# Moving the first attention layer's value projection behind the first scores on TensorE

## Chip, cores and metric

The kernel runs on one core of a Trainium2 chip. The metric is the device time of one execution in microseconds (us): the median of several executions.

## The reference

64 images of 3 x 96 x 96 are cut into 36 patches each and projected to 128 channels, and 128 text tokens per image are appended: N = 164 tokens per image. Two attention layers with 8 heads of 16 channels follow, then a mixture of 64 experts with two experts per token. The change is in the first attention layer:

```python
qkv = x @ Wqkv.T + bqkv
qkv = qkv.reshape(b, n, 3, NUM_HEADS, HEAD_DIM)
qkv = jnp.transpose(qkv, (2, 0, 3, 1, 4))
q, k, v = (qkv[0], qkv[1], qkv[2])
q = _rope(q, n, HEAD_DIM)
k = _rope(k, n, HEAD_DIM)
attn = jnp.einsum('bhqd,bhkd->bhqk', q, k) * SCALE
attn = jax.nn.softmax(attn, axis=-1)
out = jnp.einsum('bhqk,bhkd->bhqd', attn, v)
out = jnp.transpose(out, (0, 2, 1, 3)).reshape(b, n, c)
return out @ Wproj.T + bproj
```

The rotation `_rope` mixes neighbouring channels of a query or a key with a cosine and a sine. The second attention layer is the same without it. Values are not rotated in either.

## The kernel before

The program has three parts: patches (to about 180 us of the span), attention and routing of all images (to about 1850 us), and the experts with the final sums. Only the second part is touched. It is a loop over pairs of images. Each image p (0 or 1 of its pair) goes through layer a = 0 and a = 1, and each layer has a light stage (normalized rows turned, projections, maxima of the scores) and a heavy stage (scores, exponentials, weighted sums). `schedule` puts them into half steps: in each, the light stage of one image stands beside the heavy stage of the other. An iteration of the loop has four half steps: light (image 1, layer 0) with heavy (0, 0), light (0, 1) with heavy (1, 0), light (1, 1) with heavy (0, 1), and light (0, 0) of the next pair with heavy (1, 1). Each engine has its own `half`, which writes its instructions in a fixed order; semaphores join the engines.

The eight banks of the PSUM memory are split: image p has banks 4p to 4p + 3, one region `R[p]` for all its stages. A bank has 512 columns; N = 164 and 2N = 328.

In a half step with a light image in layer 0 TensorE turns the rows (L558) and computes the first scores of the heavy image (L572, from `scores`), the output projection of the layer before (L660), and then `project`: four products of queries and keys into banks 0 and 1 (L582), two products of values into columns 2N to 2N + H of the same banks (L585), one signal on `qkv_ps` for all six. `project_partners` (L604) adds the same queries and keys with neighbouring channels exchanged, into banks 2 and 3, and signals again. Two more groups of scores follow (L572), then the products for the maxima (`max_scores`, L626: the first group waits for `qkb_ready`, the second for `v_ready0`, since it overwrites banks 0 and 1), the last scores, two more groups for the maxima, each waiting for a maximum of VectorE (`max_done`), and the weighted sums (L645, waiting for `exp_done`). L653 are products whose result nobody reads.

VectorE rotates: `rotate(p, n, 0)` waits for the first signal and multiplies banks 0 and 1 with the table (L1351), `rotate(p, n, 1)` does it with banks 2 and 3, and `rotated` adds both (L1359) and signals `qkb_ready`. GpSimd adds the same two in full precision (L1101). After the statistics of another image (L1235) come four maxima (L1260).

ScalarE copies the turned rows (L852), does the four exponentials of the heavy image (L846), and after the first of them copies the values out of banks 0 and 1 (`copy_values`, L870), with these waits in `half`:

```python
if heavy:
    exponentials(hp, ha, hn, 0, 0)
if more:
    act.wait_ge(rope_step[lp], lnum * 2 + 1)
    copy_values(lp, 0, v_ready0)
if heavy:
    exponentials(hp, ha, hn, 0, 1)
```

So the copy waits for the first rotation. At the end of the half step ScalarE spreads the keys (`spread_keys`, L881), which the next heavy stage's scores wait for. `qkv_ps` rises by 5 per image, two in layer 0 and three in layer 1, and every wait on it counts in fives.

Of the kernel before, what the change touches and what calls it, by code (L numbers as in the profile page):

```python
# [28 lines left out]
N = IMG + TXT  # L29
H = 128  # L30
HALF = N // 2
# [26 lines left out]
def program(nc, x, txt, w_tok, b_tok, ln_g, ln_b, moves, ident_d, tri, rope, w_qk0, b_qk0, w_v0, b_v0,  # L58
            w_o0, w_qk1, one_row, w_v1, w_o1, g1, be1, g2, be2, w_r, w1, b1, w2, b2, out):
    with ExitStack() as ctx:  # L60
# [11 lines left out]
        ps = ctx.enter_context(nc.psum_tensor("ps", [128, 8, 512], F32))  # L72
# [271 lines left out]
        def bank(p, b, rows, c0, c1):  # L344
            return ps[0:rows, 4 * p + b, c0:c1]
# [151 lines left out]
        def _(pe):  # L497
# [79 lines left out]
            def project(p, a, n):  # L577

                pe.wait_ge(xT_ready[p], c2(n, a))
                if a == 0:  # L580
                    for g in range(4):
                        pe.matmul(bank(p, g // 2, 128, (g % 2) * N, (g % 2 + 1) * N), wqk0[:, g, :], imT[p][:, :],  # L582
                                  start=True, stop=True)
                    for t in range(2):
                        ins = pe.matmul(bank(p, t, HALF, 2 * N, 2 * N + H), imT[p][:, t * HALF:(t + 1) * HALF], wv0[:, :],  # L585
                                        start=True, stop=True)
                    ins.then_inc(qkv_ps[p], 1)
                else:
                    for b, g0 in ((3, 2), (0, 0)):
                        for g in range(2):  # L590
                            ins = pe.matmul(bank(p, b, 128, g * N, (g + 1) * N), wqk1[:, g0 + g, :], xhT[p][:, :],  # L591
                                            start=True, stop=True)
                        ins.then_inc(qkv_ps[p], 1)
                    for t in range(2):
                        ins = pe.matmul(bank(p, 1, HALF, t * H, (t + 1) * H), xhT[p][:, t * HALF:(t + 1) * HALF], wv1[:, :],
                                        start=True, stop=True)
                    ins.then_inc(qkv_ps[p], 1)

            def project_partners(p, n):

                if not first(n):
                    pe.wait_ge(h_ready[p], c2(n - 1, 1))
                for g in range(4, 8):
                    ins = pe.matmul(bank(p, g // 2, 128, (g % 2) * N, (g % 2 + 1) * N), wqk0[:, g, :],  # L604
                                    imT[p][:, :], start=True, stop=True)
                ins.then_inc(qkv_ps[p], 1)

            def max_scores(p, a, n, s, i):
# [77 lines left out]
            def half(light, heavy, more=True):  # L686
# [41 lines left out]
                else:  # L728
# [9 lines left out]
                        project_partners(lp, lnum)  # L738
                    if heavy:
                        scores(hp, ha, hn, 0, 1)  # L740
                        scores(hp, ha, hn, 1, 0)
                    if more:
                        for i in range(2):
# [69 lines left out]
        def _(act):  # L813
# [50 lines left out]
                               ACT.Identity).then_inc(lg_ready[p], 1)  # L864

            def copy_values(p, a, done):
                v = ps[0:HALF, 4 * p:4 * p + 2, 2 * N:2 * N + H]
                if a == 1:
                    v = bank(p, 1, HALF, 0, 2 * H).rearrange("p (t c) -> p t c", t=2)
                act.activation(va[p][:, :, :, 0:HD], v.rearrange("p t (h d) -> p t h d", d=HD), ACT.Identity).then_inc(done[p], 1)  # L870
# [13 lines left out]
            def half(light, heavy, more=True):  # L884
# [6 lines left out]
                if la == 1:  # L891
# [3 lines left out]
                    copy_turned(lp, 1, lnum)  # L895
                    if heavy:
                        exponentials(hp, ha, hn, 1, 0)
                    act.wait_ge(qkv_ps[lp], lnum * 5 + 4)
                    act.activation(qkb[lp][:, 0:2, :], bank(lp, 0, 128, 0, 2 * N).rearrange("p (g n) -> p g n", g=2),
                                   ACT.Identity).then_inc(qkb_ready[lp], 1)  # L900
                    act.activation(qk[lp][:, 0:2, :], bank(lp, 0, 128, 0, 2 * N), ACT.Identity).then_inc(qk_copied[lp], 1)
                    act.wait_ge(qkv_ps[lp], lnum * 5 + 5)
                    copy_values(lp, 1, v_ready1)
                    if heavy:
                        exponentials(hp, ha, hn, 1, 1)
# [12 lines left out]
                else:  # L918
                    if more:
                        copy_turned(lp, 0, lnum)  # L920
                    if heavy:
                        exponentials(hp, ha, hn, 0, 0)
                    if more:
                        act.wait_ge(rope_step[lp], lnum * 2 + 1)
                        copy_values(lp, 0, v_ready0)
                    if heavy:
                        exponentials(hp, ha, hn, 0, 1)
                        exponentials(hp, ha, hn, 1, 0)
                        exponentials(hp, ha, hn, 1, 1)
                    if later and ha == 1:  # L930
# [219 lines left out]
        def _(dve):  # L1150
# [196 lines left out]

            def rotate(p, n, m):

                dve.wait_ge(qkv_ps[p], n * 5 + (m + 1))  # L1350
                dve.tensor_tensor(rt[p][:, 4 * m:4 * m + 4, :].rearrange("p (b g) n -> p b (g n)", b=2),  # L1351
                                  R[p][:, 2 * m:2 * m + 2, 0:2 * N],
                                  ropet[:, 4 * m:4 * m + 4, :].rearrange("p (b g) n -> p b (g n)", b=2), ALU.mult
                                  ).then_inc(rope_step[p], 1)
# [5 lines left out]

            def copy_keys(p, n):

                dve.wait_ge(qkv_ps[p], n * 5 + 3)
                k = bank(p, 3, 128, 0, 2 * N).rearrange("p (g n) -> p g n", g=2)
                dve.tensor_copy(qkb[p][:, 2:4, :], k).then_inc(k_step[p], 1)
                dve.tensor_scalar(qk[p][:, 2:4, :], k, onerow[:, 0:1], None, ALU.add).then_inc(k_step[p], 1)
# [276 lines left out]
```

## Time and profile before

| | |
|---|---|
| median of 3 runs | 2471.61 us |
| lowest, highest | 2465.34, 2471.98 us |
| the profiled execution's own time | 2470.29 us |
| its span in the trace | 2468.1 us |
| busy share PE, DVE, ACT, POOL | 85%, 69%, 45%, 62% |

PE is TensorE's products and PEld its weight loads, which overlap them; DVE is VectorE, ACT is ScalarE, POOL is GpSimd. Products are pipelined and their ends are modelled, so their rows overlap a little. An fp32 product stands in the trace as two records, a bf16 product as one. The chain that ended last is followed back from the last instruction, at each step to what released it or to the instruction before it on its engine; its rows don't overlap. A bracket behind a row gives how long the engine was idle before it, and what ended that.

### The profile page before, as it was taken

How to read it: one execution, taken by the hardware profiler on the slowest of the kernel's cores; microseconds unless marked ns; L12 is line 12 of the kernel's file. 1: busy time of each engine (PE TensorE's matmuls, PEld its weight loads, DVE VectorE, ACT ScalarE, POOL GpSimd, SP SyncE). 2: the span in 40 equal slices, each digit the busy share in tenths (PEclk: the TensorE clock that was granted, in tenths of full speed). 3: DMA queues.
4: the chain of work that ended last, by engine and by line, in shares of the span. 5: the costliest groups of instructions: out<-in, count | busy, mean ns of one | idle time of the engine just before them, and what ended most of it. 6: DMA issues, size and time to landing. Idle time of an engine off the chain costs nothing.

```text
span 2468.1 us, 64704 instructions
## 1 busy us (share of the span) xinstructions
PE 2105.5 (85%) x19438; PEld 1773.7 (72%) x19439; DVE 1708.1 (69%) x4664; ACT 1100.2 (45%) x2605; POOL 1527.7 (62%) x1963
## 2 busy tenths in 40 slices
PE   4438999999999999999999999999976999999950
PEld 3326777777777777777777777777765888899950
DVE  3336778777787777877788777887765545555558
ACT  0004445544545445454555545555443545555520
POOL 0233676776767767777677776777764666666640
PEclk9669999999999999999999999999997999999985
DMA  6892000000000000000000000000015565411136
GB/s 168 202 192 57 15 15 17 18 17 12 13 15 16 18 13 13 12 13 15 10 11 10 12 15 9 10 11 12 15 32 169 155 189 152 136 37 31 31 82 195
DMA packets 182305, 133.69 MB, mean 54 GB/s; under 512 B 42986, under 2 KB 161413, under 8 KB 182276
## 3 DMA queue, kind: packets, MB, share of 16 engines
q10 hardware_dynamic: 89760, 62.00, 10.4%
q1 hardware_dynamic: 55908, 59.26, 8.0%
q0 software_dynamic: 36608, 12.07, 2.6%
q8 instruction: 15, 0.25, 0.0%
q14 instruction: 14, 0.11, 0.0%
HBM read 79.67 MB, written 68.51 MB: 60 GB/s over the span
## 4 chain that ended last, share of the span: by engine, by line
PE 55%; DVE 14%; issue 10%; ACT 8%; POOL 4%; DMA 3%; SPq 3%; DVEq 1%; ACTq 1%; POOLq 0%
PE ps L572 17%; PE ps L798 6%; PE ps L645 5%; PE ps L805 4%; PE ps L582 3%; PE ps L604 3%; PE ps L591 3%; ACT big L846 3%; PE ps L653 3%; PE ps L660 2%; PE ps L626 2%; ACT wide L881 2%; DMA big<-slots_x 2%; POOL rs L1047 2%; PE ps L558 1%
## 5 line engine op out<-in xcount | busy, mean ns | idle before, releaser
L572 PE MATMUL ps<-qm,wide 128*82 128x164 f32 x4096 | 658.4, 306 | 17.1 <-ACT wide L881 13.3
L572 PEld LDWEIGHTS ps<-qm,wide 128*82 128x82 f32 x4096 | 553.0, 152 | 41.6 <-ACT wide L881 18.3
L846 ACT ACTIVATE big<-ps 82x656 f32<-82x656 f32 x512 | 365.2, 713 | 443.0 <-PE ps L572 438.5
L1260 DVE TENSOR_REDUCE mx<-ps 82x4 f32<-82x656 f32 x512 | 407.2, 832 | 41.5 <-PE ps L626 36.9
L1082 POOL DMA_INDIRECT slots_x<-x,scu x256 | 366.9, 1433 | 101.0 <-issue 101.0
L1134 POOL DMA_INDIRECT choice_y<-big,eu x228 | 270.7, 1187 | 175.5 <-issue 78.4
L966 ACT ACTIVATE big<-ps,b1c 128x128 f32<-128x128 f32 x912 | 261.0, 368 | 237.1 <-PE ps L798 165.6
L1101 POOL TENSOR_TENSOR qk<-wide 128x656 f32<-128x656 f32 x64 | 143.6, 2244 | 201.7 <-DVE wide L1351 201.7
L798 PE MATMUL ps<-big,wide 128*128 128x128 f32 x1824 | 252.9, 282 | 17.3 <-ACT big L966 13.6
L805 PE MATMUL ps<-wide,big 128*128 x1824 | 249.4, 280 | 0.3
L798 PEld LDWEIGHTS ps<-big,wide 128*128 128x128 f32 x1824 | 227.6, 192 | 28.4 <-ACT big L966 23.2
L1506 DVE COPY wide<-wide 128x512 f32 x228 | 143.7, 630 | 149.9 <-issue 84.8
L881 ACT ACTIVATE wide<-qk 32x328 f32<-32x328 f32 x512 | 241.2, 471 | 9.4 <-POOL qk L1101 4.1
L805 PEld LDWEIGHTS ps<-wide,big 128*128 128x128 f32 x1824 | 221.2, 191 | 8.9 <-issue 3.5
L645 PE MATMUL ps<-big,va 82*32 82x164 f32 x4096 | 183.0, 307 | 15.1 <-ACT big L846 9.1
L1351 DVE TENSOR_TENSOR wide<-ps,ropet 128x656 f32<-128x656 f32 x128 | 107.7, 842 | 96.4 <-PE ps L585 77.9
L626 PE MATMUL ps<-qkb 16*82 16x164 bf16 x2048 | 150.3, 246 | 23.0 <-DVE qkb L1359 1.8
L660 PE MATMUL ps<-wo,oT 128*82 128x128 f32 x1024 | 137.6, 277 | 36.6 <-DVE oT L1379 36.6
L626 PEld LDWEIGHTS ps<-qkb 16*82 16x82 bf16 x2048 | 69.7, 110 | 114.7 <-issue 55.6
L645 PEld LDWEIGHTS ps<-big,va 82*32 82x32 f32 x4096 | 113.2, 109 | 53.0 <-ACT big L846 39.0
L660 PEld LDWEIGHTS ps<-wo,oT 128*82 128x82 f32 x1024 | 114.5, 152 | 48.7 <-DVE oT L1379 46.3
L653 PE MATMUL ps<-zeros,ident 128*128 128x512 bf16 x416 | 144.2, 384 | 0.0
(182 smaller groups left out, 3438.3 us busy)
## 6 DMA issues: line engine op xcount, KB each, us to landing
wide<-in_w SPq DMA_DIRECT2D x128, 256.0 KB
slots_x<-zeros ACTq DMA_DIRECT2D x4, 5289.0 KB, 50.9
big<-slots_x ACTq DMA_DIRECT2D x228, 64.5 KB
choice_y<-zeros ACTq DMA_DIRECT2D x32, 328.0 KB
store<-in_x SPq DMA_DIRECT2D x64, 108.0 KB
big<-choice_y ACTq DMA_DIRECT2D x16, 320.0 KB
wide<-choice_y ACTq DMA_DIRECT2D x16, 320.0 KB
slots_x<-x,scu POOLq DMA_INDIRECT x256, 3.9
```

Source lines behind the costliest of these rows:

```text
L572: ins = pe.matmul(bank(p, j, HALF, g * N, (g + 1) * N), keys[p][:, j, g, s * HALF:(s + 1) * HALF], qm[p][:, g, :], start=True, stop=True)
L626: ins = pe.matmul(bank(p, j, HALF, g * N, (g + 1) * N), qkb[p][r:r + HD, g, s * HALF:(s + 1) * HALF], qkb[p][r:r + HD, 2 + g, :], start=Tr ...
L645: ins = pe.matmul(ps[32 * j:32 * j + 32, 4 * p, g * N:(g + 1) * N], va[p][:, s, 4 * g + j, :], pT[p][:, s, 2 * j + g, :], start=(s == 0), ...
L660: ins = pe.matmul(bank(p, 2, HALF, t * H, (t + 1) * H), oT[p][:, g, t * HALF:(t + 1) * HALF], (wo0 if a == 0 else wo1)[:, g, :], start=(g ...
L798: pe.matmul(ps[:, 2 + f, 0:128], w1c[p % 2][:, f * 128:(f + 1) * 128], eT[p % 2][:, :], start=True, stop=True).then_inc(h_ps, 1)
L805: ins = pe.matmul(ps[:, 6 + p % 2, 0:128], hT[p % 2][:, f, :], wring[:, bass.ds(b, 1), F + f * H:F + (f + 1) * H].rearrange("p o h -> p (o ...
L846: act.activation(pT[p][:, s, 4 * half:4 * half + 4, :].rearrange("p (b g) n -> p b (g n)", b=2), R[p][0:HALF, 2 * half:2 * half + 2, 0:2 * ...
L881: ins = act.activation(keys[p][32 * j:32 * j + 32, j, :, :], qk[p][32 * j:32 * j + 32, 2:4, :], ACT.Identity)
L966: act.activation(hT[p % 2][:, f, :], ps[:, 2 + f, 0:128], ACT.Gelu_apprx_tanh, bias=b1c[:, bass.ds(look[0], 1), f]).then_inc(gelu_done, 1)
L1082: pool.indirect_dma_start(slots_x[0:SLOTS, :], bass.IndirectOffsetOnAxis(ap=scu[p][:, t, k:k + 1], axis=0), x2[p][:, t, k, :], None, bound ...
L1134: pool.indirect_dma_start(choice_y[:, :], bass.IndirectOffsetOnAxis(ap=eu[p][:, 0:1], axis=0), ey[p][:, :], None, bounds_check=CHOICES - 1 ...
L1260: dve.tensor_reduce(mx[p][:, s, :].rearrange("p (g j r) -> p j g r", g=2, j=4)[:, b:b + 2, :, HD], R[p][0:HALF, b:b + 2, 0:2 * N].rearrang ...
```

## The change

The values of layer 0 leave `project`, so queries and keys signal alone. A new `project_values` waits for the first rotation and writes the values into columns 0 to H of banks 0 and 1. It stands on TensorE behind the first half's second group of scores. On ScalarE the copy of the values moves behind the second exponentials and waits for the values' own signal, the third on `qkv_ps` for this image; this counter now rises by 6 per image.

```diff
--- before.py
+++ after.py
@@ -579,10 +579,7 @@
                 pe.wait_ge(xT_ready[p], c2(n, a))
                 if a == 0:
                     for g in range(4):
-                        pe.matmul(bank(p, g // 2, 128, (g % 2) * N, (g % 2 + 1) * N), wqk0[:, g, :], imT[p][:, :],
-                                  start=True, stop=True)
-                    for t in range(2):
-                        ins = pe.matmul(bank(p, t, HALF, 2 * N, 2 * N + H), imT[p][:, t * HALF:(t + 1) * HALF], wv0[:, :],
+                        ins = pe.matmul(bank(p, g // 2, 128, (g % 2) * N, (g % 2 + 1) * N), wqk0[:, g, :], imT[p][:, :],
                                         start=True, stop=True)
                     ins.then_inc(qkv_ps[p], 1)
                 else:
@@ -603,6 +600,14 @@
                 for g in range(4, 8):
                     ins = pe.matmul(bank(p, g // 2, 128, (g % 2) * N, (g % 2 + 1) * N), wqk0[:, g, :],
                                     imT[p][:, :], start=True, stop=True)
+                ins.then_inc(qkv_ps[p], 1)
+
+            def project_values(p, n):
+
+                pe.wait_ge(rope_step[p], n * 2 + 1)
+                for t in range(2):
+                    ins = pe.matmul(bank(p, t, HALF, 0, H), imT[p][:, t * HALF:(t + 1) * HALF], wv0[:, :],
+                                    start=True, stop=True)
                 ins.then_inc(qkv_ps[p], 1)
 
             def max_scores(p, a, n, s, i):
@@ -738,6 +743,9 @@
                         project_partners(lp, lnum)
                     if heavy:
                         scores(hp, ha, hn, 0, 1)
+                    if more:
+                        project_values(lp, lnum)
+                    if heavy:
                         scores(hp, ha, hn, 1, 0)
                     if more:
                         for i in range(2):
@@ -864,7 +872,7 @@
                                ACT.Identity).then_inc(lg_ready[p], 1)
 
             def copy_values(p, a, done):
-                v = ps[0:HALF, 4 * p:4 * p + 2, 2 * N:2 * N + H]
+                v = ps[0:HALF, 4 * p:4 * p + 2, 0:H]
                 if a == 1:
                     v = bank(p, 1, HALF, 0, 2 * H).rearrange("p (t c) -> p t c", t=2)
                 act.activation(va[p][:, :, :, 0:HD], v.rearrange("p t (h d) -> p t h d", d=HD), ACT.Identity).then_inc(done[p], 1)
@@ -895,11 +903,11 @@
                     copy_turned(lp, 1, lnum)
                     if heavy:
                         exponentials(hp, ha, hn, 1, 0)
-                    act.wait_ge(qkv_ps[lp], lnum * 5 + 4)
+                    act.wait_ge(qkv_ps[lp], lnum * 6 + 5)
                     act.activation(qkb[lp][:, 0:2, :], bank(lp, 0, 128, 0, 2 * N).rearrange("p (g n) -> p g n", g=2),
                                    ACT.Identity).then_inc(qkb_ready[lp], 1)
                     act.activation(qk[lp][:, 0:2, :], bank(lp, 0, 128, 0, 2 * N), ACT.Identity).then_inc(qk_copied[lp], 1)
-                    act.wait_ge(qkv_ps[lp], lnum * 5 + 5)
+                    act.wait_ge(qkv_ps[lp], lnum * 6 + 6)
                     copy_values(lp, 1, v_ready1)
                     if heavy:
                         exponentials(hp, ha, hn, 1, 1)
@@ -920,11 +928,12 @@
                         copy_turned(lp, 0, lnum)
                     if heavy:
                         exponentials(hp, ha, hn, 0, 0)
+                    if heavy:
+                        exponentials(hp, ha, hn, 0, 1)
                     if more:
-                        act.wait_ge(rope_step[lp], lnum * 2 + 1)
+                        act.wait_ge(qkv_ps[lp], lnum * 6 + 3)
                         copy_values(lp, 0, v_ready0)
                     if heavy:
-                        exponentials(hp, ha, hn, 0, 1)
                         exponentials(hp, ha, hn, 1, 0)
                         exponentials(hp, ha, hn, 1, 1)
                     if later and ha == 1:
@@ -1347,7 +1356,7 @@
 
             def rotate(p, n, m):
 
-                dve.wait_ge(qkv_ps[p], n * 5 + (m + 1))
+                dve.wait_ge(qkv_ps[p], n * 6 + (m + 1))
                 dve.tensor_tensor(rt[p][:, 4 * m:4 * m + 4, :].rearrange("p (b g) n -> p b (g n)", b=2),
                                   R[p][:, 2 * m:2 * m + 2, 0:2 * N],
                                   ropet[:, 4 * m:4 * m + 4, :].rearrange("p (b g) n -> p b (g n)", b=2), ALU.mult
@@ -1360,7 +1369,7 @@
 
             def copy_keys(p, n):
 
-                dve.wait_ge(qkv_ps[p], n * 5 + 3)
+                dve.wait_ge(qkv_ps[p], n * 6 + 4)
                 k = bank(p, 3, 128, 0, 2 * N).rearrange("p (g n) -> p g n", g=2)
                 dve.tensor_copy(qkb[p][:, 2:4, :], k).then_inc(k_step[p], 1)
                 dve.tensor_scalar(qk[p][:, 2:4, :], k, onerow[:, 0:1], None, ALU.add).then_inc(k_step[p], 1)
```

The order of the instructions shows what moves. The first place is TensorE, the half step with light image 0 of the next pair in layer 0 and heavy image 1; names carry the image's number, and line numbers behind the change are shifted (L604 is L601, L585 is L609, L626 is L631, L645 is L650). Before:

```order
L660 MATMUL ps<-wo1,oT0 82x128 x4
L582 MATMUL ps<-imT0,wqk0 128x164 x4
L585 MATMUL ps<-wv0,imT0 82x128 x2
L604 MATMUL ps<-imT0,wqk0 128x164 x4
L572 MATMUL ps<-qm1,wide 82x164 x8
L626 MATMUL ps<-qkb0 82x164 x8
L572 MATMUL ps<-qm1,wide 82x164 x4
L626 MATMUL ps<-qkb0 82x164 x8
L645 MATMUL ps<-big1,va1 32x164 x16
```

and in the changed kernel:

```order
L665 MATMUL ps<-wo1,oT0 82x128 x4
L582 MATMUL ps<-imT0,wqk0 128x164 x4
L601 MATMUL ps<-imT0,wqk0 128x164 x4
L572 MATMUL ps<-qm1,wide 82x164 x4
L609 MATMUL ps<-wv0,imT0 82x128 x2
L572 MATMUL ps<-qm1,wide 82x164 x4
L631 MATMUL ps<-qkb0 82x164 x8
L572 MATMUL ps<-qm1,wide 82x164 x4
L631 MATMUL ps<-qkb0 82x164 x8
L650 MATMUL ps<-big1,va1 32x164 x16
```

The two products of values move from between the four and the four products of queries and keys to the middle of the eight products of scores. The number of products is the same.

The second place is ScalarE, the half step with light image 1 and heavy image 0 at the head of the loop (L870 is L878, L846 is L854; ISA and REGISTER_ALU set the registers that waits compare with). Before:

```order
L852 ACTIVATE imT1<-ps 127x164
L845 ISA
L846 ACTIVATE big0<-ps 82x656
L870 ACTIVATE va1<-ps 82x16x16
L845 REGISTER_ALU
L846 ACTIVATE big0<-ps 82x656
L845 REGISTER_ALU
L846 ACTIVATE big0<-ps 82x656
L845 REGISTER_ALU
L846 ACTIVATE big0<-ps 82x656
L933 REGISTER_ALU
```

and in the changed kernel:

```order
L860 ACTIVATE imT1<-ps 127x164
L853 ISA
L854 ACTIVATE big0<-ps 82x656
L853 REGISTER_ALU
L854 ACTIVATE big0<-ps 82x656
L934 ISA
L878 ACTIVATE va1<-ps 82x16x16
L853 REGISTER_ALU
L854 ACTIVATE big0<-ps 82x656
L853 REGISTER_ALU
L854 ACTIVATE big0<-ps 82x656
L942 REGISTER_ALU
```

The copy of the values now stands behind the second of the four exponentials, not behind the first.

## Rows read from the trace of the kernel before

**Rows 1.** The page, its head and part 1: busy us (share) x instructions.
```profile
span 2468.1 us, 64704 instructions
PE 2105.5 (85%) x19438; PEld 1773.7 (72%) x19439; DVE 1708.1 (69%) x4664; ACT 1100.2 (45%) x2605; POOL 1527.7 (62%) x1963
```

**Rows 2.** The chain that ended last, 1007 to 1060 us: start us, us, what.
```profile
1010.26 1.11 PE ps L582 x8
1011.38 0.44 PE ps L585 x4
1011.82 1.12 PE ps L604 x8
1012.93 2.23 PE ps L572 x16
1015.16 0.28 PE ps L626 x8
1015.44 1.29 PE ps L572 x8
```

**Rows 3.** The timeline of PE: start us, us, engine, line, op, out<-in.
```profile
1012.77 2.39 PE L572 MATMUL ps<-qm,wide 128*82 128x164 f32 x16
1015.09 0.35 PE L626 MATMUL ps<-qkb 16*82 16x164 bf16 x8
...
1020.24 1.34 PE L572 MATMUL ps<-qm,wide 128*82 128x164 f32 x8 [0.42 <-ACT wide L881]
```

**Rows 4.** The timeline of DVE, the same half step.
```profile
1011.86 0.84 DVE L1351 TENSOR_TENSOR wide<-ps,ropet 128x656 f32<-128x656 f32 x1 [1.13 <-PE ps L585]
1012.97 0.84 DVE L1351 TENSOR_TENSOR wide<-ps,ropet 128x656 f32<-128x656 f32 x1 [0.27 <-PE ps L604]
1013.85 0.84 DVE L1359 TENSOR_TENSOR qkb<-wide 128x656 bf16<-128x656 f32 x1
...
1015.24 0.24 DVE L1235 BATCH_NORM_AGGREGATE mv<-stat 82x2 f32<-82x6 f32 x2 [0.16 <-DVE stat L1230]
1015.47 3.14 DVE L1260 TENSOR_REDUCE mx<-ps 82x4 f32<-82x656 f32 x4
```

**Rows 5.** The line L1351 over the run: what it waited for (us, times).
```profile
  PE ps L585: 77.9, 64
```

**Rows 6.** The timeline of PE, instructions that began before 1015.15 us.
```profile
1015.09 0.28 PE L626 MATMUL ps<-qkb 16*82 16x164 bf16 x4
```

**Rows 7.** The timeline of PEld, the weight loads of the same half step.
```profile
1012.63 2.24 PEld L572 LDWEIGHTS ps<-qm,wide 128*82 128x82 f32 x16
1015.09 0.17 PEld L626 LDWEIGHTS ps<-qkb 16*82 16x82 bf16 x8 [0.22 <-issue]
...
1017.11 0.15 PEld L626 LDWEIGHTS ps<-qkb 16*82 16x82 bf16 x4 [0.31 <-DVE mx L1260]
1017.51 1.00 PEld L645 LDWEIGHTS ps<-big,va 82*32 82x32 f32 x32 [0.26 <-ACT big L846]
```

**Rows 8.** The timeline of ACT, the same half step.
```profile
1012.73 0.38 ACT L870 ACTIVATE va<-ps 82x256 f32<-82x256 f32 x1 [2.59 <-DVE wide L1351]
1014.08 0.72 ACT L846 ACTIVATE big<-ps 82x656 f32<-82x656 f32 x1 [0.97 <-PE ps L572]
1015.20 0.71 ACT L846 ACTIVATE big<-ps 82x656 f32<-82x656 f32 x1 [0.40 <-PE ps L572]
1016.75 0.71 ACT L846 ACTIVATE big<-ps 82x656 f32<-82x656 f32 x1 [0.84 <-PE ps L572]
...
1018.27 1.92 ACT L881 ACTIVATE wide<-qk 32x328 f32<-32x328 f32 x4
```

**Rows 9.** The chain that ended last, 180 to 216 us.
```profile
185.19 0.85 PE ps L585 x4
...
188.27 0.85 DVE wide L1351
```

**Rows 10.** Windows: us, busy PE, PEld, DVE, ACT, POOL, granted clock, DMA, GB/s.
```profile
182.00:189.00 7.00, 5.78 (x22) 5.16 (x20) 2.17 (x4) 0.69 (x2) 0.85 (x2) 0.54 0.93 193
```

## Prediction

> **What bounds the kernel now.** I read the page first. It gives the span of this execution and the busy shares [rows 1]: TensorE is busy for 2105.5 us of 2468.1, 85%, and no other engine comes near. A share says only where to look, so the chain that ended last comes next, over one loop iteration in the middle of the attention part [rows 2]. In a half step whose light image is in its first layer, the chain stays on TensorE from its first scores to its last: L582 for 1.11 us, L585 for 0.44, L604 for 1.12, L572 for 2.23, L626 for 0.28 and L572 for 1.29, each row beginning where the one above ends. The values (L585) are one link of that chain, and they are the one that moves. After the last scores the chain goes over ScalarE's exponentials (L846). In the half step where the light image has number 0 these are followed by the copies of the keys (L881), whose end releases the next half step's scores after 0.42 us of idle TensorE [rows 3]; in the other one they are followed by the weighted sums (L645) and VectorE's work behind them.
>
> VectorE is not on this chain in the first-layer half. It waits 1.13 us for L585 before its first rotation and 0.27 us for L604 before its second [rows 4]. Over the run the first of these waits comes to 77.9 us in 64 pieces [rows 5], one for each image. The reader should see two things here: the wait is real and the change does shorten it, but it is idle time of an engine that TensorE keeps supplied.
>
> **What the change does, part by part.** No instruction of the arithmetic is added or removed. Per image TensorE gets one more signal and one more wait.
>
> *Queries and keys signal alone.* VectorE's first rotation starts 0.04 us after its releaser's end: L585 ends at 1011.38 + 0.44 = 1011.82 [rows 2], the rotation starts at 1011.86 [rows 4]. Now L582 releases it, at 1011.38, so it starts at 1011.42 and ends at 1012.26. L604 follows directly and ends at 1011.38 + 1.12 = 1012.50 in place of 1012.94. The second rotation then starts at 1012.53 in place of 1012.97, and the sum behind it (L1359) ends at 1014.25 in place of 1014.69. VectorE and, at its releaser L1351, GpSimd are 0.44 us earlier.
>
> *What this lead is worth.* The maximum scores on TensorE (L626) wait for that sum, but stand behind both groups of scores and the values, and start at 1015.09 [rows 3]. They were 0.40 us late for a sum finished at 1014.69; now they are 0.84 us late for it. TensorE's order up to there holds the same instructions, so its start doesn't move. VectorE's four maxima (L1260) start at 1015.47, directly behind the statistics that end at 1015.24 + 0.24 [rows 4]. The first four L626 end at 1015.37 [rows 6], and with VectorE free earlier the maxima can start at about 1015.40: 0.07 us gained. TensorE's last L626 wait 0.31 us for these maxima and could load that much earlier. But the next weights to load (L645) wait 0.26 us for ScalarE [rows 7], whose exponentials run from 1016.75 to 1017.46 [rows 8], released by the last L572 of the chain. They start no earlier, so the 0.07 us ends there. I take zero.
>
> *The first layer's values behind the first scores.* They take 0.44 us wherever they stand [rows 2]: on the path before, on the path after. Their new wait is for the first rotation, done at 1012.26. TensorE reaches them when the first half of the sixteen L572 records is done, at 1012.50 + 2.23/2 = 1013.61, so the semaphore has been up for over 1 us; nothing queued behind them is held. The cost of a satisfied wait on TensorE is bounded from the rows. Between the two groups inside those sixteen records stands such a wait already, and the records load in 2.24 us with no idle time [rows 7], 0.14 us each: zero. The upper end is the passage from L572 to L626, which also has a wait but changes the form of the operands: loads pause for 0.22 us [rows 7], of which 1015.09 - 1012.77 - 2.23 = 0.09 us is seen in the starts of the products [rows 3]. I take zero, since the values' weights have the same 128 rows and 82 columns as the scores'.
>
> *One signal more.* L582 signals nothing before, and its eight records take 1.11 us, 0.139 each; the sixteen of L572 carry two signals and take 2.23, again 0.139 each [rows 2]. A signal costs nothing to be seen. The Trainium skill, page "TensorE: Matmul & The Clock Gate", section "The cost: per-tile semaphore tail", says that increments on completion serialize at 26.3 ns each; by that, as an estimate, 64 more would add 1.7 us. The rows here don't show it for signals this far apart.
>
> *ScalarE's order.* The second exponentials no longer stand behind the copy of the values (L870), which waited 2.59 us for the first rotation [rows 8]. They start where their scores end, at about 1013.64 in place of 1014.08, and run 0.71 us to 1014.35. The values are done by 1013.61 + 0.44 = 1014.05, so the copy runs from about 1014.38 to 1014.76. The third exponentials start at 1015.20 as before, and the second L626 group, which waits for the copy, stands at about 1015.2: the copy has 0.4 us to spare. That spare time is the cover under which I cost the later copy at nothing. If it were gone, the L626 group would be late by the remainder, and everything behind it on TensorE with it.
>
> *The head.* The first image has no scores of another beside it, and there the chain does go over VectorE: L585 takes 0.85 us from 185.19 [rows 9], twice its later 0.44, with a mean granted clock of 0.54 around it [rows 10], and after L604 comes the second rotation at 188.27 [rows 9]. That releases the sum, the maxima and all the rest. With L585 out of the way, L604 ends 0.85 us earlier; the values then run under the rotation and the sum. Gain 0.85 us, once.
>
> **The sum.** 63 halves × 0 - 0.85 us against this execution's own 2470.29 us gives 2469.44. The median of the three runs lies 1.32 us above this execution, so the predicted median is 2471.61 - 0.85 = 2470.8 us. The measurement can tell about 0.3%, which is 7.4 us, or 0.12 us per half over 63: smaller effects count as no change.
>
> **The rivals.**
>
> *The maxima decide (within "same").* If the weighted sums wait for the last L626 as much as for the exponentials, the 0.07 us come through: 63 × 0.07 = 4.4 us, 2466.4. For it: the 0.31 us wait of L626. Against: the load of L645 begins 0.05 us after the exponentials' end. Chance 0.12.
>
> *The whole lead comes through (faster).* If what releases the next half step were VectorE or GpSimd after all, 63 × 0.44 = 27.7 us, 2443. For it: 77.9 us of waits on L585. Against: the chain holds no VectorE row in the first-layer half before L645. The keys' copies start at 1018.27 [rows 8], behind ScalarE's own work; GpSimd's sum, released at 1013.81, would have to take over 4 us to hold them. Chance 0.06.
>
> *TensorE pays for the new borders (slower).* Place: before L609 (the values in the changed kernel) and between it and the next L572. If the weight load there pauses as it does before L626, each half is longer by up to 0.22 us at one border: 63 × 0.22 = 13.9 us, 2484.7; with both borders, 27.7 us, 2498.5. It decides from 0.12 us per half. For it: loads pause at every passage to L626, by the same 0.22. Against: the passages L582 to L585 to L604 mix two forms of weights with no idle time, and the chain rows adjoin. Chance 0.06.
>
> That the change doesn't do what it says can be set aside: the order of instructions shows the values two links later on TensorE, and the copy one exponential later on ScalarE.
>
> **How the numbers follow.** Forecast 0.76, maxima 0.12, whole lead 0.06, borders 0.06. So faster by over 0.3% has 0.06, slower 0.06, within 0.3% 0.88. The range leaves out the two outer cases. Its low end takes the maxima's 2466.4 less the scatter of some 3 us between the median and the ends of the runs: 2463. Its high end takes the smaller border price of 0.09 us × 63 = 5.7 us and rounds up over 2476.5: 2477.
>
> **What would show it.** In the changed profile the chain should still be gapless on TensorE in this half, in the order keys and queries, partners, four L572 products, L609, four more. VectorE's first rotation should wait for L582 and about 0.7 us, not 1.13; the maxima should now wait a little for L626; and ScalarE's second exponentials should start right behind their scores, with the copy of the values behind them. The wrong forecast would show as idle time of TensorE before L609 or the L572 behind it (slower), or as an earlier start of L645 relative to the half's first L572 (faster).

## The result, and the profile after

| | before | after |
|---|---|---|
| median, lowest to highest | 2471.03 us, 2465.34 to 2477.77 (7 runs) | 2478.77 us, 2476.15 to 2485.37 (7 runs) |
| ratio of after to before | | 1.0036, 95% interval 1.0019 to 1.0053 |
| the profiled execution | 2470.29 us, span 2468.1 us | 2477.44 us, span 2475.3 us |

By the ratio the changed kernel is slower by 0.36%; the medians differ by 7.7 us. The predicted time was 2470.8 us with a range up to 2477, so the result lies above the range.

The place that the change touches comes first. The chain that ended last, over one iteration in the middle of the attention part of the changed kernel (start us, us, what):

```profile
1015.47 1.11 PE ps L582 x8
1016.59 1.11 PE ps L601 x8
1017.70 1.11 PE ps L572 x8
1018.82 0.44 PE ps L609 x4
1019.25 1.11 PE ps L572 x8
1020.37 0.28 PE ps L631 x8
1020.65 1.29 PE ps L572 x8
```

It answers to [rows 2]. The values (L609) take their 0.44 us two links later, and each row still begins where the one above it ends. From the first L582 to the end of the last L572 it is 1020.65 + 1.29 - 1015.47 = 6.47 us, and 1015.44 + 1.29 - 1010.26 = 6.47 before. The timelines of DVE and ACT in the same half step:

```profile
1016.63 0.84 DVE L1360 TENSOR_TENSOR wide<-ps,ropet 128x656 f32<-128x656 f32 x1 [0.69 <-PE ps L582]
1020.67 3.14 DVE L1269 TENSOR_REDUCE mx<-ps 82x4 f32<-82x656 f32 x4 [0.42 <-PE ps L631]
```

```profile
1018.85 0.72 ACT L854 ACTIVATE big<-ps 82x656 f32<-82x656 f32 x1 [3.52 <-PE ps L572]
1019.47 0.37 ACT L878 ACTIVATE va<-ps 82x256 f32<-82x256 f32 x1
1021.96 0.71 ACT L854 ACTIVATE big<-ps 82x656 f32<-82x656 f32 x1 [0.84 <-PE ps L572]
```

The first rotation (L1360) waits 0.69 us, and for L582 now, in place of 1.13 us for L585 [rows 4]. The maxima (L1269) now wait, 0.42 us, for TensorE's L631. The copy of the values (L878) stands behind the second exponentials and ends at 1019.84, half a microsecond ahead of the L631 that need it. The last exponentials wait for L572 as long as before, 0.84 us [rows 8]. The time between two copies of turned rows on ScalarE (L852, now L860) is 12.20 us in one kind of half step and 39.33 us for the other three together, in both kernels. So the attention part does what was forecast, and the loss is elsewhere.

To find it I cut both spans at four points: the first copy of turned rows, the last L572, the first gelu product of the experts (L798, now L806) and the last weighted expert output. Windows of the two longest pieces, attention and experts: us, busy PE, PEld, DVE, ACT, POOL, granted clock, DMA, GB/s. Before:

```profile
182.30:1838.00 1655.70, 1546.81 (x15135) 1261.61 (x15135) 1298.01 (x3473) 825.57 (x1655) 1144.38 (x1446) 1.00 0.07 15
1876.70:2379.20 502.50, 473.00 (x3875) 447.93 (x3875) 253.49 (x682) 262.29 (x913) 319.63 (x450) 1.00 0.37 106
```

After:

```profile
176.10:1833.40 1657.30, 1523.00 (x15008) 1262.65 (x15135) 1297.32 (x3473) 818.70 (x1655) 1146.68 (x1446) 0.99 0.07 16
1873.20:2387.30 514.10, 475.56 (x3875) 452.24 (x3875) 252.59 (x683) 262.98 (x913) 320.95 (x450) 0.99 0.37 103
```

The attention part has 1.6 us more; of the pieces not shown, the one between these two has 1.1 us more and the sums at the end have 0.9 us less. The expert part, in which the change touches no instruction, takes **514.1 us in place of 502.5**, with the same counts of instructions. (The part ahead of 182.3 and 176.1 us is untouched too. It came out between 175.9 and 187.3 us over all traces of this study, in no order with the kernels: chance. It is 6.2 us shorter in after's trace, and so the two profiled executions differ by less than the parts behind it do.)

The expert part is a loop of four blocks a pass (`block_order`; its jump back is L392 in both kernels). ScalarE does the blocks' gelus there (L966, now L975), issues the DMA of the next rows (L952, now L961), and at the head of each pass loads registers from a table (L404). The median time of a pass, jump to jump on ScalarE, is 8.453 us before and 8.655 after: 0.202 us over 56 passes is 11.3 us, as much as this part lost. (Single passes of the first thirty vary by up to 3 us.) The chain shows where in a pass. Before, from the last DMA of a pass to the first gelu of the next:

```profile
2114.90 0.34 ACTq L952
2115.24 0.03 issue
2115.27 0.04 ACTq L392
...
2115.33 0.04 ACTq L392
2115.37 0.09 issue
2115.46 0.07 ACTq L392
...
2115.56 0.31 ACTq L404
...
2116.56 0.38 ACT big L966
```

After:

```profile
2214.92 0.34 ACTq L961
2215.26 0.10 issue
2215.36 0.04 ACTq L392
...
2215.42 0.04 ACTq L392
2215.47 0.21 issue
2215.68 0.07 ACTq L392
...
2215.78 0.31 ACTq L404
...
2216.78 0.38 ACT big L975
```

ACTq is ScalarE's sequencer. The same instructions stand in both. Two steps differ. The jump (second L392 row to the third, start to start) takes 2115.46 - 2115.33 = 0.13 us before and 2215.68 - 2215.42 = 0.26 after; over the 55 jumps back the medians are 0.131 and 0.260. And the first L392 row follows the DMA's end after 0.10 us in place of 0.03, in every pass. Together 0.20 us a pass.

The one thing that the change adds to ScalarE's code is the row `L934 ISA` of the listing ahead of the prediction. It stands twice in the body of the attention loop. Line L934 in the trace of after:

```profile
L934 ACTq FUSED_REGOPS  x60: 37/37/37, 245.9 to 1782.2; - x60
```

Sixty executions of 37 ns are 2.2 us, off the chain. But in ScalarE's program two more instructions stand ahead of the expert loop. I give places in the code by ScalarE's records in the trace, from 0, with the body of each loop counted once; a DMA has two records, a register move and the DMA itself. So counted the loop's 71 are numbers 248 to 318 before and 250 to 320 after. My theory: **there is a fixed place in ScalarE's code, just ahead of number 319, and a loop that lies across it pays 0.129 us at its jump, and its instruction 319 comes 0.068 us late, in every pass.** Before, the loop ended just ahead of it. VectorE's expert loop has moved as well, from numbers 679 to 725 (its own count) to 676 to 722, but its jump takes 0.288 us in both kernels.

### The profile page after: what moved, and what is told of

It is laid out like the page before. It is cut to its first block, busy times and chain, and to the rows that moved or that the text cites. A ratio compares the mean times of both kernels' runs of the same rounds, so it can differ in the third digit from the quotient of the medians.

```text
span 2475.3 us, 64546 instructions
## 1 busy us (share of the span) xinstructions
PE 2084.0 (84%) x19310; PEld 1778.8 (72%) x19439; DVE 1705.6 (69%) x4664; ACT 1094.0 (44%) x2605; POOL 1531.3 (62%) x1963
## 4 chain that ended last, share of the span: by engine, by line
PE 58%; DVE 14%; issue 9%; ACT 8%; POOL 4%; DMA 3%; SPq 2%; ACTq 1%; DVEq 1%; POOLq 0%
PE ps L572 17%; PE ps L806 7%; PE ps L813 6%; PE ps L650 5%; PE ps L582 3%; PE ps L601 3%; PE ps L588 3%; ACT big L854 3%; PE ps L631 2%; PE ps L665 2%; ACT wide L889 2%; POOL rs L1056 2%; DMA big<-slots_x 2%; PE ps L658 2%; PE ps L558 2%
## 5 line engine op out<-in xcount | busy, mean ns | idle before, releaser
L572 PE MATMUL ps<-qm,wide 128*82 128x164 f32 x4096 | 668.7, 306 | 17.0 <-ACT wide L889 13.3
L854 ACT ACTIVATE big<-ps 82x656 f32<-82x656 f32 x512 | 365.3, 713 | 612.2 <-PE ps L572 607.7
L572 PEld LDWEIGHTS ps<-qm,wide 128*82 128x82 f32 x4096 | 551.9, 152 | 41.4 <-ACT wide L889 18.3
L1269 DVE TENSOR_REDUCE mx<-ps 82x4 f32<-82x656 f32 x512 | 407.3, 833 | 68.1 <-PE ps L631 65.0
L975 ACT ACTIVATE big<-ps,b1c 128x128 f32<-128x128 f32 x912 | 261.7, 368 | 247.8 <-PE ps L806 148.9
L806 PE MATMUL ps<-big,wide 128*128 128x128 f32 x1824 | 255.5, 284 | 24.5 <-ACT big L975 22.1
L806 PEld LDWEIGHTS ps<-big,wide 128*128 128x128 f32 x1824 | 230.1, 194 | 35.4 <-ACT big L975 31.2
L650 PE MATMUL ps<-big,va 82*32 82x164 f32 x4096 | 184.1, 309 | 15.1 <-ACT big L854 9.1
L631 PE MATMUL ps<-qkb 16*82 16x164 bf16 x2048 | 150.3, 246 | 38.6 <-issue 16.1
L1360 DVE TENSOR_TENSOR wide<-ps,ropet 128x656 f32<-128x656 f32 x128 | 107.8, 842 | 67.9 <-PE ps L582 49.6
L650 PEld LDWEIGHTS ps<-big,va 82*32 82x32 f32 x4096 | 113.4, 109 | 53.3 <-ACT big L854 39.0
L631 PEld LDWEIGHTS ps<-qkb 16*82 16x82 bf16 x2048 | 69.7, 110 | 114.0 <-issue 55.6
L1518 DVE COPY big<-ps 128x128 f32<-128x128 f32 x228 | 66.2, 290 | 114.3 <-PE ps L799 111.0
```

The costliest lines, as they stand in the source:

```text
L572: ins = pe.matmul(bank(p, j, HALF, g * N, (g + 1) * N), keys[p][:, j, g, s * HALF:(s + 1) * HALF], qm[p][:, g, :], start=True, stop=True)
L631: ins = pe.matmul(bank(p, j, HALF, g * N, (g + 1) * N), qkb[p][r:r + HD, g, s * HALF:(s + 1) * HALF], qkb[p][r:r + HD, 2 + g, :], start=Tr ...
L650: ins = pe.matmul(ps[32 * j:32 * j + 32, 4 * p, g * N:(g + 1) * N], va[p][:, s, 4 * g + j, :], pT[p][:, s, 2 * j + g, :], start=(s == 0), ...
L806: pe.matmul(ps[:, 2 + f, 0:128], w1c[p % 2][:, f * 128:(f + 1) * 128], eT[p % 2][:, :], start=True, stop=True).then_inc(h_ps, 1)
L854: act.activation(pT[p][:, s, 4 * half:4 * half + 4, :].rearrange("p (b g) n -> p b (g n)", b=2), R[p][0:HALF, 2 * half:2 * half + 2, 0:2 * ...
L975: act.activation(hT[p % 2][:, f, :], ps[:, 2 + f, 0:128], ACT.Gelu_apprx_tanh, bias=b1c[:, bass.ds(look[0], 1), f]).then_inc(gelu_done, 1)
```

## The experiments

The added instructions are signals to a semaphore that nothing waits for behind them. They stand once, ahead of the expert loop, and change only where its code lies. N is each kernel's number on ScalarE:

```diff
+            for _ in range(N):
+                act.sem_inc(waits_passed, 1)
             act.wait_ge(table_step, 13)
             act.wait_ge(slots_zeroed, 16 * (B // GRP) + 32)
```

They follow each other every 0.07 us (e10), so 80 of them take some 5 us, once, while the part ahead is still at work. All results, with the kernel before as measured beside them (2472.32 us in the first four, 2471.44 in the next four, 2472.45 in the last four); jump and pass are medians of ScalarE in the profiled execution:

| kernel | median us (runs) | ratio, interval | jump | pass | expert part |
|---|---|---|---|---|---|
| e1: before, N = 2 | 2480.31 (12) | 1.0037, 1.0022 to 1.0052 | 0.260 | 8.656 | 512.1 |
| e2: after, N = 6 | 2479.49 (12) | 1.0029, 1.0009 to 1.0048 | 0.260 | 8.588 | 513.2 |
| e3: after, N = 2 | 2486.12 (11) | 1.0052, 1.0036 to 1.0068 | 0.260 | 8.657 | 512.3 |
| e4: after again | 2481.72 (12) | 1.0040, 1.0022 to 1.0059 | 0.260 | 8.650 | 513.7 |
| e5: after, N = 65 | 2480.39 (11) | 1.0041, 1.0026 to 1.0056 | 0.260 | 8.655 | 511.7 |
| e6: after, N = 65, 27 on VectorE | 2483.20 (8) | 1.0044, 1.0029 to 1.0060 | 0.260 | 8.653 | 512.0 |
| e7: before, 24 on VectorE | 2473.83 (12) | 1.0004, 0.9990 to 1.0019 | 0.131 | 8.458 | 506.1 |
| e8: before again | 2470.72 (1) | | 0.131 | 8.456 | 503.1 |
| e9: after, N = 69 | 2472.01 (12) | 0.9991, 0.9974 to 1.0007 | 0.155 | 8.480 | 507.3 |
| e10: after, N = 80 | 2470.87 (12) | 0.9992, 0.9977 to 1.0007 | 0.155 | 8.476 | 502.8 |
| e11: before, N = 71 | 2472.63 (12) | 0.9994, 0.9982 to 1.0007 | 0.155 | 8.477 | 504.0 |
| e12: after, N = 69, 27 on VectorE | 2468.86 (12) | 0.9984, 0.9971 to 0.9998 | 0.155 | 8.479 | 503.0 |

### Two instructions in the kernel before (e1)

```diff
+            for _ in range(2):
+                act.sem_inc(waits_passed, 1)
             act.wait_ge(table_step, 13)
```

> The kernel before, with two more sequencer instructions on ScalarE just ahead of the expert part, where the change puts two more inside the attention loop; nothing else of the change is in it. Position theory (ScalarE's jump back to the head of the expert loop costs more when its code lies two instructions further on): the jump's gap to the next ScalarE instruction goes from 0.131 to about 0.26 us, the expert part from 499 to about 510 us, the time to about 2482, as slow as the changed kernel or slower by its 0.85 us of head. Transfer theory (the expert part happened to have slower transfers, or the edit changes them some other way): no change, 2471. Attention theory (the edit costs something in the attention part): no change, 2471.

Nothing of the change is in this kernel but the shift of the code, and it is slower by the same 0.37%. The chain that ended last, at the end of a pass:

```profile
2000.44 0.34 ACTq L952
2000.79 0.10 issue
2000.88 0.04 ACTq L392
...
2000.94 0.04 ACTq L392
2000.99 0.21 issue
2001.20 0.07 ACTq L392
```

Both late steps are there, 0.10 and 2001.20 - 2000.94 = 0.26 us. The shift alone makes the slowdown.

### Where the place is (e2, e3, e4)

The changed kernel with N = 6 and N = 2, and once more as it is.

> The changed kernel with six more sequencer instructions on ScalarE ahead of the expert part, so that the expert loop's head lies 8 instructions from where it lay before the change. Position theory, if what counts repeats every 8 instructions or fewer: jump 0.13 us, expert part about 499 us, time about 2470. If it repeats over longer distances the jump may stay at 0.26. Transfer theory and attention theory: 2479 as the changed kernel.

> The changed kernel with two more on ScalarE ahead of the expert part, 4 instructions from where the loop lay before. Position theory: jump 0.13 and about 2470 if what counts repeats every 4, jump 0.26 and about 2479 if only every 8 or more. Transfer and attention theories: 2479.

> The changed kernel itself once more, for a second trace. Position theory: jump 0.26 us in all passes, expert part 510 us again, time about 2479; attention part from first L860 to last L572 about 1654.7 us if the two late steps of 1.6 and 1.2 us in the first trace were chance, 1657.3 if they belong to the change. Transfer theory: the expert part scatters by some us about 505.

In all three the jump is 0.260 us. With N = 6 the loop lies 8 instructions behind its first position and still pays, so the price doesn't come and go with every eighth instruction. The late instruction of a pass wanders as a fixed place would have it: in after and e1 it is the last but one of the loop (L392), in e3 it is two instructions ahead of that, at the DMA's register move, and in e2 six ahead, at a register operation of the last gelu. Each time it is number 319: the loop begins at 250, 252 and 256, and the late one is 69, 67 and 63 behind its first. In e2 it stands where the engine is still busy with another gelu, and the pass is longer than before's 8.456 us (e8) by 0.132, the jump alone. The repeat, e4, gives 2481.72 us and an expert part of 513.7 us: the loss stays, and e3's 2486.12 us has the same pass, so its excess over e4 isn't from the loop.

### The whole loop behind the place, first try (e5, e6)

The expectation counts by the program's listing, in which a DMA is one instruction and the late one had been the 312th. N = 65 puts the loop's first instruction there; by the trace's records it is number 315. In e6 VectorE's expert loop, which lies across a place of its own in every kernel so far (number 703 by VectorE's records), is moved as well:

```diff
+            for _ in range(27):
+                dve.sem_inc(waits_passed, 1)
             block_order(dve, lambda m: [lambda p=p: looked_up(m, p) for p in range(RING)],
```

> The changed kernel with 65 more sequencer instructions on ScalarE ahead of the expert part, while ScalarE waits there anyway. The three shifted kernels showed one late instruction per pass, always at the same place of the code, the 312th ScalarE instruction by my count, and before the change the loop ended just ahead of it. Here the loop's head is that 312th instruction, so the loop doesn't straddle the place. Straddling theory: jump 0.13 us, no late instruction, expert part 502.5 us, and what is left of the change is the attention part: -0.85 us at the head and the short drops of TensorE's clock, so about 2472 beside 2472 of the kernel before. If only nearness to the old address counts: jump 0.26 and about 2480.

> As the run above, and with 27 more sequencer instructions on VectorE ahead of its expert loop, whose head then is the 695th; in both traces VectorE has one late instruction per pass, 0.118 us late, at its 695th, and a jump of 0.288 us. Straddling theory: VectorE's jump falls to about 0.16 us. If VectorE's looks ahead are on the path of the expert loop, up to 0.24 x 56 = 13 us less, 2459; if ScalarE alone sets the pace at the loop's border, the same 2472.

On ScalarE this missed: jump 0.260, pass 8.655. The gaps within a pass show why. The late instruction (0.097 us behind the one before it, 0.029 before) is now the fifth of the loop, the one behind the second L404: 315 + 4 = 319 again. The listing had misled the count by four, since the loop has four DMAs. So the loop still lay across, by four. On VectorE it worked: its jump fell from 0.288 to 0.191 us and its own late instruction was gone.

### VectorE alone, and before again (e7, e8)

> The kernel before with 24 more sequencer instructions on VectorE ahead of its expert loop (head at the 695th), ScalarE as before. Straddling theory: VectorE's jump 0.16 us in place of 0.288. Time 2459 if VectorE sets the pace at the loop's border, 2472 if ScalarE does.

> The kernel before, for a second trace. Expert part 502.5 us and jump 0.131 us again by the straddling theory. If drops of TensorE's clock inside the attention loop belong to the change, none here; if they come and go with the start of the run, one to four, at 1.2 us each.

VectorE's jump is 0.191 us in place of 0.288, and the pass of 8.458 us is that of before (8.456 in e8). VectorE has the same kind of place, but the jump of ScalarE alone is on the path at the border of two passes. The expert part of e7 has 3 us more than e8's with the same median pass; half of that is one of the first passes, 11.21 us against 9.76.

### The whole loop behind the place (e9 to e12)

> The changed kernel with 69 more ScalarE instructions ahead of its loops (some 0.06 us each, 4 us once at most, beside the first loads). In the kernel with 65 the expert loop's late instruction was its fifth, so the place lay 4 instructions behind the loop's head: 69 put the head on it, and the whole loop behind it. Theory (a loop that lies across a fixed place in the code pays 0.129 us at its jump and 0.068 us at the place, in each pass): jump at the loop's end 0.131 us, no instruction 0.068 us late, a pass of 8.43 to 8.46 us, the expert part 502 to 506 us in place of 512 to 514, and 2465 to 2474 us in all, at the kernel before or 1 us under it. Rival (the length of the code ahead, or this change's TensorE order, slows the expert part wherever the loop lies): jump 0.260 us, a pass of 8.65 us, the expert part 512 us, 2478 to 2484 us in all.

> The changed kernel with 80 more ScalarE instructions: the whole expert loop lies 11 instructions beyond the place. Theory (only whether the loop lies across the place counts): as with 69, jump 0.131 us, a pass of 8.43 to 8.46 us, expert part 502 to 506 us, 2465 to 2474 us. Rival (the head has to stand exactly at the place, or the place comes again after some 64 instructions, and the loop of 67 with its DMAs reaches it at its other end): jump 0.260 us again, expert part 512 us, 2478 to 2484 us.

> The kernel before with 71 more ScalarE instructions, so that its expert loop's head lies where that of the changed kernel with 69 does. Its loop was whole before, ahead of the place, and is whole again behind it: jump 0.131 us, a pass of 8.45 us, expert part 502 to 504 us, 2468 to 2475 us, the same as the kernel before. Beside the changed kernel with 69 it shows what the change does with the code's place taken out: by the prediction's own sum 0.85 us less in the changed one, and within 2 us if TensorE's clock falls in one more short stretch. Rival (more code ahead of the loops costs by itself): 2478 us or more.

> The changed kernel with 69 more ScalarE and 27 more VectorE instructions: both engines' expert loops whole. Theory: jump 0.131 us on ScalarE and 0.191 us on VectorE; a pass of 8.43 to 8.46 us, since VectorE isn't on the path at the loop's border; 2465 to 2474 us, the same as with 69 on ScalarE alone within 2 us. Rival (VectorE's jump decides once ScalarE's is short): a pass 0.1 us shorter than with 69 alone, 5 us less in all.

The loop begins at number 319 in e9, e11 and e12, and at 330 in e10. With N = 69 the changed kernel is back at 2472.01 us, with N = 80 at 2470.87. The end of a pass in e10, the chain again:

```profile
2114.08 0.34 ACTq L961
2114.42 0.03 issue
2114.45 0.04 ACTq L392
...
2114.51 0.04 ACTq L392
2114.56 0.11 issue
2114.67 0.07 ACTq L392
```

The late instruction is gone (0.03 us behind the DMA), and the jump takes 2114.67 - 2114.51 = 0.16 us. That is 0.024 more than the 0.131 expected, in all four kernels, and the pass of 8.476 to 8.480 us is longer than 8.456 by the same amount. The expert part of e10, by the window from its first gelu product to the last weighted output:

```profile
1876.00:2378.90 502.90, 475.26 (x3875) 449.22 (x3875) 253.61 (x683) 261.53 (x913) 320.55 (x450) 0.99 0.38 106
```

502.9 us in place of 514.1: the loss is taken back by eighty instructions that compute nothing. e9's 507.3 us missed its expectation (502 to 506). One of its passes took 11.51 us where e10's took 8.99; every trace has one pass of 11.0 to 11.4 us at the same turn (the 28th), and after, e2, e4 and e7 have one or two more, as e9 has, so it is taken for scatter. Over the table the loops that lie across (e1 to e6) stand at ratios of 1.0029 to 1.0052, those that don't (e7, e9 to e12) at 0.9984 to 1.0004, and no interval of the one group meets one of the other, except e2's with e7's. e12 is the fastest kernel of the study; its gain over before is 0.16%, the interval ends at 0.9998, and e9 (0.9991), which differs from it by VectorE's place alone, is within it. VectorE's shorter jump gave no shorter pass (8.479 against 8.480).

e11 and e9 differ by the change alone, with the code's place taken out: 2472.63 and 2472.01 us. The expected 0.85 us is below what the runs can tell.

## Why the prediction was wrong

**The attention loop: right.** The chain over the half step, the first rotation's wait (0.69 us where about 0.7 was named), the maxima that now wait for TensorE, and the copy behind the second exponentials came as described. The 0.44 us that VectorE gained ended at TensorE. The place of the slower rival, a pause at the new borders, shows nothing: no row of idle time stands around L609 in the chain. The weight loads of that half step (PEld):

```profile
1018.51 0.51 PEld L609 LDWEIGHTS ps<-wv,imT 128*82 128x82 f32 x4
1018.98 1.10 PEld L572 LDWEIGHTS ps<-qm,wide 128*82 128x82 f32 x8
1020.29 0.16 PEld L631 LDWEIGHTS ps<-qkb 16*82 16x82 bf16 x8 [0.22 <-issue]
```

The pause of 0.22 us stands before L631 as in [rows 7], and not before L609 or the L572 behind it.

**The signal: right.** L582's eight records take 1.11 us with the signal as without it. The estimate of 1.7 us from the 26.3 ns of the Trainium skill, page "TensorE: Matmul & The Clock Gate", section "The cost: per-tile semaphore tail", doesn't show.

**The head: right in kind, its size not firm.** The link L585 of 0.85 us [rows 9] is gone from the chain of after:

```profile
176.45 2.56 PE ps L582 x8
179.01 2.20 PE ps L601 x8
```

From the first to the second copy of turned rows it is 12.40 us before and 11.55 after, 0.85 less. In the other traces of kernels with the old order this piece took 11.12 to 11.91 us, in those with the new one 11.28 to 11.55, since the clock is still low there in part: the same eight L604 take 2.20 us in before and 1.13 in e11. So the gain is between nothing and 0.85 us, once.

**The failed step: what was costed at nothing without being named.** The sum was "63 halves × 0 - 0.85 us", with the rest of the program silently kept. The part on the change opens with "No instruction of the arithmetic is added or removed. Per image TensorE gets one more signal and one more wait", and the paragraph on ScalarE's order prices only what moved there. The added row `L934 ISA` stood in the listing and was taken for free. Its own time was indeed free. Its place in the code was not: +0.20 us in each of 56 passes of another loop is 11.3 us, less 0.32 us at the loop's exit (the instruction behind the loop used to be late once, by 0.389 us against 0.069), less up to 0.85 us at the head. That is some 10 us, against a measured difference of 2478.77 - 2471.03 = 7.7 us, whose interval (0.19% to 0.53%) reaches from 4.7 to 13.1 us. The slower rival had the right sign for a wrong reason; that the time moved its way was luck.

**What TensorE feels of it.** What ScalarE waited for, from 2080 to 2370 us (us in total, times, longest; the rows on L798 and L806, waits within a pass, left out), before:

```profile
ACT big L966 <- POOL eu L1128: 56.2, 32, 4.3
```

and after:

```profile
ACT big L975 <- PE ps L813: 55.4, 29, 2.4
ACT big L975 <- POOL eu L1137: 9.8, 4, 4.4
```

The long wait at the border of two passes is 56.2 / 32 = 1.76 us before and 55.4 / 29 = 1.91 after. In before it is ended mostly by GpSimd's look-up (L1128), and in after it is put down to the last product, long done: what ends it is ScalarE's own sequencer, which gives no signal. TensorE's products' wait for that gelu, by the view of the gelu's line in the same stretch, before:

```profile
  PE ps L798: 11.8, 31
```

and after:

```profile
  PE ps L806: 17.2, 32
```

0.38 us a pass became 0.54. In the same view its weight loads' wait went from 18.3 us (33 times) to 23.4 (32), 0.55 to 0.73 a pass, the 0.2 us of a pass nearly whole.

**TensorE's clock: not part of the answer, as far as shown.** Twice in the attention part of after the granted clock fell for a short stretch, inside two half steps at 1256 and 1553 us. The first (columns as above):

```profile
1256.00:1260.00 4.00, 3.79 (x29) 2.10 (x30) 2.56 (x6) 1.69 (x4) 3.15 (x3) 0.57 0.19 42
```

0.57 means that most of this stretch ran at the lower of the clock's two levels (1.2 GHz), with TensorE busy in 3.79 of its 4.00 us. Each costs about 1.2 us: the piece of three half steps that holds one takes 40.53 us in place of 39.33. Two of them, less the head's 0.85, are the 1.6 us by which the attention part grew. The profile of before has none. Over all traces, kernels with the old order of TensorE have 0, 1, 1, 2 and 5 such stretches, those with the new order 0 to 5. e9, with four of them, takes 1659.6 us for its attention part, and e11, with five and the old order, 1661.4. So they are no effect of the change that these runs can show. What makes the clock fall there stays open.

## What to carry to other kernels

An edit has a cost that its own lines don't show: it moves all code of the same engine behind it. Before a loop that runs many short passes is taken as unchanged, count each engine's instructions ahead of it in both kernels, by the trace's records. If the count differs, leave room in the range for a fraction of a microsecond per pass, on both sides. And where a loss appears in a part that nobody touched, compare the engines' jumps at the loop's end before looking for contention: padding that does nothing decides the question in one run.

## What the runs showed of the hardware

The price of a loop that lies across such a place was not expected: on ScalarE 0.129 us at the jump (0.260 against 0.131; against the 0.155 of N = 69 it is 0.105) and 0.068 at the place; on VectorE 0.097 at the jump (0.288 against 0.191) and one instruction late too. It isn't paid by fetching code again. The queues that carry instructions (packets, MB, share), in the page of after:

```profile
q8 instruction: 15, 0.25, 0.0%
q14 instruction: 14, 0.11, 0.0%
```

The page of before has the same two rows. In none of the fourteen traces does an instruction packet start between the first passes of the expert loop and its last jump; in after the packets stand at 1890.98 and 2405.18 us, and the last jump at 2379.8.

ScalarE's code has a second place of the kind. With N = 69, 71 or 80 the last loop of ScalarE, eight passes of loads at the end, lies across number 447, and that instruction comes 0.107 us behind the one before it in place of 0.029 (e9, e11). So two places were found on ScalarE, **128 instructions apart** by the trace's records, and VectorE's at 703 would be three such steps behind 319, which may be chance. The packets of q14 hold 0.11 MB / 14 = 8 KB each, which for 128 instructions is 64 bytes each; which engine a packet is for, the rows don't say.

The Trainium skill, page "Runtime: NRT & Kernel Launch", section "Instruction fetch mechanics", says that each engine's instruction memory is refilled in blocks of 256 instructions, that crossing a border is mostly hidden, and that a jump stalls when its target isn't in the current two blocks. The trace agrees on borders and on no fetch at a jump close to one. It differs on the distance, 128 here, and on the cost: the jump whose target is in reach, across the border, took 0.129 us more, each time, and here it was not hidden.

The jump has more levels than across and not across. On ScalarE it takes 0.131 us where the loop's last instruction is the last one ahead of a place (the expert loop of before, 248 to 318, and the last loop with N = 65, 417 to 446). It takes 0.155 where the loop lies whole between two places and ends further from the next one (the expert loop with N = 69, 71 or 80, and the last loop of before, 350 to 379). Across a place it is 0.260 in the expert loop and 0.238 in the last. In the 0.131 cases the instruction behind the loop comes 0.35 us behind the last jump, once. Why the levels are these stays open: none of the runs was made to tell them apart.
